# Cross attention: from PE transposes of fp32 probabilities to DMA transposes of fp16 parts, with the rounds reordered

## The chip, the cores and the metric

The kernel runs on one core of one Trainium2 chip. The metric is the device time of one execution in microseconds, as the median of a few executions. Before the change it is 784.06 us (three runs, 782.31 to 785.9).

## The reference

Two layers of a decoder over x of shape 2 x 256 x 512, all in float32, six blocks with a layer norm after each. Only the fifth block, the cross attention of layer 1, is changed:

```
q = rmsnorm((x @ wq.T)   as 32 heads of 128) * q_norm_w         # 2 x 256 queries
k = rmsnorm((ctx @ wk.T) as  8 heads of 128) * k_norm_w         # 2 x 512 keys
v = (ctx @ wv.T)         as  8 heads of 128
scores = q @ k.T / sqrt(128) + mask        # query head h uses key/value head h // 4
attn   = softmax(scores);  out = (attn @ v) @ wo.T
x      = layernorm(x + out)
```

Ahead of it stand a masked GEMM, a fake-quantized product with the context, a dense layer with cluster selection, and a self attention of 32 heads of 16; behind it a mixture of experts.

## The kernel before, in words

Every engine has one program written out by hand, in order, and the engines meet through counting semaphores; nothing is scheduled by a planner. TensorE is kept near float32 precision by splitting each operand into a high and a low part of type float32r and adding three products (`product`, L1682 to L1686: high x low, low x high, high x high). The high part is a copy by ScalarE, the low part a subtraction by VectorE or GpSimd.

The cross attention runs over 8 groups (one key/value head each) of 8 units (batch b = u // 4, one query head j = u % 4). A unit has 256 queries in two halves q of 128 rows, against 512 keys. The steps of a unit in the kernel before, with their functions and lines:

- PE `unit_scores` (L1684 to L1686 with kl, kh): 2 x 3 matmuls of 512 columns into a bank for each half.
- DVE `scores_max` (L1494): adds the mask, writes the negated scores to `px[k]` in SBUF and keeps the row minimum. Call it MX.
- ACT `scores_exp` (L963): the exponential, with the row sum. Call it EX.
- DVE `probs_norm` (L1501, L1503): reciprocal of the sum, product with the row.
- PE `transpose_unit` (L2029): 2 x 4 transposes of 128 x 128 float32, into banks 2 and 3.
- ACT `probs_high` (L969), DVE `probs_low` (L1509): the two parts of the transposed probabilities.
- PE `unit_output`: 12 matmuls of 256 columns (4 blocks of keys, three products) into bank 4.
- ACT `output_high` (L974), DVE `output_low` (L1514): the two parts of the output of the head.

In the round of unit u, each engine goes through its part of several units, then through the work for the next group: PE does the query projection of the next group (`query_chunk`, rounds 2 to 5, 12 matmuls of 512 columns each), the output projection (`project`, rounds 6, 7 and 0, 1 of the next group, 12 matmuls each) and `transpose_queries` (rounds 4 to 7). ACT does `query_square` (L941, L947), `query_high` (L956) and the high parts of the weights and of keys and values (L826, L923, L928, L934). DVE does `query_sum` (L1470, L1472), `query_rows` (L1477), `query_low` (L1484) and `add_projection` (L1519). GpSimd does the low parts (L603, L612, L617, L622) and `query_power` (L627), which stands between `query_sum` and `query_rows`. SP loads the weights of query and output projection alternately into one staging tile `stg`.

The self attention before it already uses DMA transposes of fp16 parts: ACT L841 and DVE L1349 write the high and low part `phl` (128 x 384 each) and SP transposes 128 x 768 at once into `ptb` (L409), 64 times.

## Time and profile before

| | us |
|---|---|
| median of 3 runs | 784.06 |
| the profiled execution | 781.6 |
| its span | 779.8 |
| PE busy in the span | 711.4 (91%) |
| DVE busy | 594.0 (76%) |
| ACT busy | 477.5 (61%) |
| POOL busy | 331.5 (43%) |

The profiled execution lies 2.5 us below the median. The busy time of an engine is the union of its instructions. In the list of groups the mean of one matmul includes the time in its pipeline; the pace of matmuls is the distance from one start to the next in the timeline, and the same holds, by about 0.1 us, for ACT and DVE. "Idle before" with a releaser names what an engine waited for.

### The profile page before, as it was taken

To read this page: it belongs to the slowest core of one execution; us is meant where nothing else is said; L and a number is where in the kernel's file an instruction comes from. 1 tells how busy PE (TensorE), PEld (TensorE's weight loads), DVE (VectorE), ACT (ScalarE), POOL (GpSimd) and SP (SyncE) were. 2 spreads that over 40 slices of the span, in tenths; PEclk is the share of its full clock that TensorE was granted. 3 is DMA by queue.
4 is the path that set the end of the run, shared out by engine and by line. 5 is a ranking of instruction groups with operands and counts; after the bars stand their busy time and mean duration, and the time that the engine had idled before them with its cause. 6 is when DMAs were issued, how large, how long until landed. Compare 5 with 4: busy or idle time off the path is not lost.

```text
span 779.8 us, 14031 instructions
## 1 busy us (share of the span) xinstructions
PE 711.4 (91%) x4191; PEld 579.3 (74%) x4191; DVE 594.0 (76%) x1531; ACT 477.5 (61%) x995; POOL 331.5 (43%) x322
## 2 busy tenths in 40 slices
PE   5888988888988759899999999999999999999895
PEld 2355866666666547688888888888888888888784
DVE  4778666777777637878879879789788788798866
ACT  2852347778888753677576666676665665766610
POOL 0165985555555354343344145234324341522323
PEclk9889999999999979999999999999999999999998
DMA  8720305344444551030110111011101101030101
GB/s 315 268 109 4 131 8 89 74 87 91 94 84 94 120 127 55 1 108 2 55 55 2 54 54 54 0 54 54 39 15 54 54 0 54 0 108 0 43 2 54
DMA packets 73042, 51.92 MB, mean 67 GB/s; under 512 B 52976, under 2 KB 57584, under 8 KB 73008
## 3 DMA queue, kind: packets, MB, share of 16 engines
q1 hardware_dynamic: 73008, 51.50, 23.6%
q8 instruction: 17, 0.28, 0.2%
q14 instruction: 17, 0.14, 0.1%
HBM read 37.86 MB, written 1.05 MB: 50 GB/s over the span
## 4 chain that ended last, share of the span: by engine, by line
PE 55%; DVE 14%; DMA 9%; ACT 9%; issue 7%; POOL 5%; SPq 1%; DVEq 0%; ACTq 0%; POOLq 0%
PE bank L1684 14%; PE bank L1686 14%; PE bank L1685 14%; DMA ptb<-phl 7%; PE bank L2029 7%; DVE ptl L1509 2%; DMA ctxn<-in_ctx 2%; DVE phl L1349 2%; DVE px L1494 1%; ACT wqh L826 1%; POOL wkl L503 1%; ACT px L963 1%; POOL wvl L508 1%; PE bank L1997 1%; PE bank L1707 1%
## 5 line engine op out<-in xcount | busy, mean ns | idle before, releaser
L963 ACT ACTIVATE px<-px,small 128x512 f32<-128x512 f32 x128 | 91.5, 717 | 121.8 <-DVE small L1494 121.8
L612 POOL TENSOR_TENSOR wol<-stg,woh 128x512 fp32r<-128x512 f32 x32 | 40.4, 1296 | 113.3 <-ACT woh L923 113.3
L1509 DVE TENSOR_TENSOR ptl<-bank,pth 128x512 fp32r<-128x512 f32 x128 | 82.2, 683 | 5.6 <-ACT pth L969 4.5
L627 POOL TENSOR_TENSOR small<-small,half 128x4 f32<-128x4 f32 x32 | 36.1, 1128 | 116.3 <-DVE small L1472 116.3
L1494 DVE CUSTOM_DVE_ANT_0 px<-bank,mk 128x512 f32<-128x512 f32 x128 | 82.9, 682 | 1.6 <-PE bank L1686 1.6
L1684 PE MATMUL bank<-ptl,vh 128*128 128x256 f32 x256 | 74.8, 292 | 5.6 <-DVE ptl L1509 3.7
L1685 PE MATMUL bank<-pth,vl 128*128 128x256 f32 x256 | 72.2, 282 | 0.0
L1686 PE MATMUL bank<-pth,vh 128*128 128x256 f32 x256 | 72.2, 282 | 0.0
L2029 PE MATMUL bank<-cst,px 128*128 128x128 f32 x512 | 70.4, 278 | 1.1 <-DVE px L1503 1.0
L969 ACT ACTIVATE pth<-bank 128x512 fp32r<-128x512 f32 x128 | 69.5, 596 | 1.7 <-PE bank L2029 0.9
L1503 DVE TENSOR_SCALAR px<-px,small 128x512 f32<-128x512 f32 x128 | 62.6, 489 | 4.5
L1383 DVE CUSTOM_DVE_ANT_0 rowp<-bank,bias 128x128 f32<-128x128 f32 (+1 forms) x128 | 40.6, 354 | 30.8 <-PE bank L1870 27.4
L2029 PEld LDWEIGHTS bank<-cst,px 128*128 128x128 f32 x512 | 57.4, 142 | 5.8 <-DVE px L1503 3.1
L834 ACT ACTIVATE rowp<-rowp,nrm 128x128 f32<-128x128 f32 (+1 forms) x128 | 51.9, 450 | 9.2 <-DVE nrm L1383 8.8
L1684 PE MATMUL bank<-kl,qth 128*128 128x512 f32 x128 | 56.2, 439 | 0.6 <-DVE qtl L1484 0.6
L1514 DVE TENSOR_TENSOR otl<-bank,oth 128x256 fp32r<-128x256 f32 x64 | 27.0, 421 | 38.5 <-ACT oth L974 38.1
L1684 PEld LDWEIGHTS bank<-ptl,vh 128*128 128x128 f32 x256 | 48.6, 190 | 8.7 <-issue 7.4
L1349 DVE SCALAR_TENSOR_TENSOR phl<-rowp,phl 128x384 f16<-128x384 f32 x64 | 42.4, 663 | 12.6 <-ACT phl L841 12.1
L1684 PE MATMUL bank<-wql,xth 128*128 128x512 f32 x128 | 51.1, 399 | 0.7 <-ACT yb L941 0.7
L1684 PE MATMUL bank<-wol,oth 128*128 128x512 f32 x128 | 50.4, 394 | 1.0 <-issue 1.0
L1686 PE MATMUL bank<-kh,qth 128*128 128x512 f32 x128 | 50.7, 396 | 0.0
L1685 PE MATMUL bank<-wqh,xtl 128*128 128x512 f32 x128 | 50.5, 395 | 0.0
(248 smaller groups left out, 2097.6 us busy)
## 6 DMA issues: line engine op xcount, KB each, us to landing
stg<-in_wqT SPq DMA_DIRECT2D x8, 1024.0 KB, 5.5
stg<-in_woT SPq DMA_DIRECT2D x8, 1024.0 KB, 5.2
waraw<-in_waT SPq DMA_DIRECT2D x1, 3072.0 KB, 15.4
ctxn<-in_ctx SPq DMA_DIRECT2D x2, 1024.0 KB, 13.8
ctr<-in_ctxT SPq DMA_DIRECT2D x8, 256.0 KB, 2.9
wkraw<-in_wkT SPq DMA_DIRECT2D x1, 2048.0 KB, 7.7
wvraw<-in_wvT SPq DMA_DIRECT2D x1, 2048.0 KB, 8.0
m<-in_m0T SPq DMA_DIRECT2D x2, 512.0 KB, 3.7
```

The source lines that it names most:

```text
L834: act.activation(r, r, ACT.Exp, scale=-1.0, bias=nrm[:, 2 * (u % 2) + q:2 * (u % 2) + q + 1])\
L963: act.activation(px[k][:], px[k][:], ACT.Exp, scale=-1.0, bias=xmx[:, k:k + 1], accum_out=xz[:, k:k + 1]).then_inc(s_exp, 1)
L969: act.activation(pth[:, :, q * P:(q + 1) * P], bank[2 + q][:].rearrange("p (k q) -> p k q", q=P), ACT.Copy).then_inc(p_high, 1)
L1349: dve.scalar_tensor_tensor(phl[:, u % 2, 1, :], r, PSCALE, phl[:, u % 2, 0, :], ALU.mult, ALU.subtract).then_inc(phl_ready, 1)
L1383: dve.tensor_tensor_reduce(rowp[:, u % 2, cols], bank[1 + u % 2][:, cols], bias[:, u // 2 % 2, cols], -1.0, 3e38, ALU.add, ALU.min, nrm[:, ...
L1494: dve.tensor_tensor_reduce(px[k][:], of[:], mk[:, q, :], -1.0, 3e38, ALU.add, ALU.min, xmx[:, k:k + 1]).then_inc(s_max, 1)
L1503: dve.tensor_scalar(px[k][:], px[k][:], xzi[:, k:k + 1], None, ALU.mult).then_inc(p_norm, 1)
L1509: dve.tensor_tensor(ptl[:, :, cols], bank[2 + q][:].rearrange("p (k q) -> p k q", q=P), pth[:, :, cols].bitcast(F32), ALU.subtract).then_i ...
L1684: pe.matmul(into, lh, rl, start=first, stop=False)
L1685: pe.matmul(into, ll, rh, start=False, stop=False)
L1686: return pe.matmul(into, lh, rh, start=False, stop=last)
L2029: ins = pe.transpose(bank[2 + q][:, n * P:(n + 1) * P], px[k][:, n * P:(n + 1) * P], ident)
```

## The change

The probabilities are no longer transposed by PE. ACT writes `px` times the reciprocal of the row sum (times 32768) as fp16 (`rows_high`), DVE the remainder as fp16 (`rows_low`), both into `p16`; SP transposes each half (high and low part, 128 x 1024) by DMA into `pt16`, and `unit_output` waits for both halves. `probs_norm`, `transpose_unit`, `probs_high` and `probs_low` are gone. The values are fp16 parts too, scaled by a factor that comes from their largest magnitude (`values_max`, one reduction of 1024 columns for each of 8 tiles, seven of them inside the self attention at u == 6, then `values_bound`, one small matmul, `values_scale`), so GpSimd has one more instruction for each half group of values, and `output_high` and `output_low` scale back. All scores rotate through banks 0 to 3. In round u, PE does the scores of unit u + 2 first, DVE does `row_scales(u+1)`, `output_low(u-1)`, `rows_low(u+1)` and then `scores_max(u+2)`, and ACT does `output_high(u-1)`, `rows_high(u+1)`, (`query_high`), `scores_exp(u+2)`; the work for the next group comes behind these. The weights have two raw tiles in place of `stg`, and GpSimd's order is another one.

```diff
@@ SP
+            def transpose_parts(g, u):
+                for q in range(2):
+                    sp.wait_ge(r_low, g * 16 + 2 * u + q + 1)
+                    if not (isinstance(g, int) and g * 8 + u < 2):
...
+                        sp.wait_ge(a_done, g * 8 + u - 1)
...
+                    sp.dma_start_transpose(pt16[u % 2][:, q]..., p16[u % 2][:, q]...).then_inc(d_px[2 * (u % 2) + q], 16)
@@ GpSimd
             def values_low(g, b):
+                pool.wait_ge(v_scale, CT + 4)
+                pool.tensor_tensor(vsc[:, b], vf[...], vscale..., ALU.mult).then_inc(vx_split, 1)
+                pool.wait_ge(vx_split, g * 4 + 2 * b + 1)
                 pool.wait_ge(vx_high, g * 2 + b + 1)
+                pool.tensor_tensor(vl[:, b], vsc[:, b], vh[:, b], ALU.subtract).then_inc(vx_split, 1)
+            def pool_group(g, more):
+                if more:
+                    wq_low(g + 1)
                 if not (isinstance(g, int) and g == 0):
                     values_low(g, 1)
-                wo_low(g)
                 if more:
+                    keys_low(g + 1, 0)
                     query_power(g * T + T, 0)
-                    keys_low(g + 1, 0)
                     query_power(g * T + T + 1, 1)
+                wo_low(g, (0, 1))
+                if more:
+                    query_power(g * T + T + 2, 0)
+                wo_low(g, (2, 3))
+                if more:
+                    query_power(g * T + T + 3, 1)
                     values_low(g + 1, 0)
...
                     keys_low(g + 1, 1)
@@ ACT
+            def rows_high(g, u):
+                act.wait_ge(z_inv, 2 * (g * 8 + u) + 2)
+                for q in range(2):
...
+                        act.wait_ge(d_px[k], 16 * (g * 4 + u // 2))
+                    act.activation(p16[u % 2][:, q, 0, :], px[k][:], ACT.Copy, scale=xzi[:, k:k + 1]).then_inc(r_high, 1)
@@ act_group, after output_high(g, u - 1)
+                    if u < 7:
+                        rows_high(g, u + 1)
...
+                    if more and u >= 4:
+                        query_high(g * T + T + u - 4, u - 4)
+                    if u < 6:
                         scores_exp(g, u + 2)
+                    elif more:
+                        scores_exp(g + 1, u - 6)
                     if more and 2 <= u < 6:
                         query_square(g * T + T + u - 2, u % 2)
+                    if u == 0 and not first:
+                        values_high(g, 1)
+                    if more and u == 1:
                         keys_high(g + 1, 0)
+                    if u in (3, 4):
+                        wo_high_half(g, u - 3)
+                    if more and u == 6:
                         values_high(g + 1, 0)
                     if more and u == 7:
                         keys_high(g + 1, 1)
+                    if most and u == 7:
+                        wq_high_parts(g + 2)
@@ DVE
+            def values_max(i):
+                dve.tensor_reduce(vmax[:, bass.ds(i, 1)], vf[:, bass.ds(i, 1), :], AX_X, ALU.max, apply_absolute_value=True).then_inc(v_scale, 1)
+            def row_scales(g, u):
+                dve.wait_ge(s_exp, g * 16 + 2 * u + 2)
+                dve.tensor_scalar(xzs[:, s], xz[:, s], 1.0 / PSCALE, None, ALU.mult).then_inc(z_inv, 1)
+                dve.wait_ge(z_inv, 2 * (g * 8 + u) + 1)
+                dve.reciprocal(xzi[:, s], xzs[:, s]).then_inc(z_inv, 1)
+            def rows_low(g, u):
+                for q in range(2):
+                    dve.wait_ge(r_high, g * 16 + 2 * u + q + 1)
+                    dve.scalar_tensor_tensor(p16[u % 2][:, q, 1, :], px[k][:], xzi[:, k:k + 1], p16[u % 2][:, q, 0, :],
+                                             ALU.mult, ALU.subtract).then_inc(r_low, 1)
@@ dve_group: row_scales(u+1), output_low(u-1), rows_low(u+1), scores_max(u+2), then
+                    if more and 3 <= u < 7:
                         query_sum(g * T + T + u - 3, (u - 3) % 2)
...
                     if more and u >= 4:
                         query_low(g * T + T + u - 4, u - 4)
+                    if more and 3 <= u < 7:
+                        query_rows(g * T + T + u - 3, (u - 3) % 2)
+                    if u < 2 and not first:
+                        add_projection(g * T - 2 + u, 2 + u)
+                    if u == 6:
+                        add_projection(g * T, 0)
+                    if u == 7 and more:
+                        add_projection(g * T + 1, 1)
@@ PE: pe_group
                 for u in range(8):
+                    if more and u >= 4:
+                        transpose_queries(g * T + T + u - 4, u % 2)
+                    if u < 6:
+                        unit_scores(g, u + 2)
                     elif more:
+                        unit_scores(g + 1, u - 6)
+                    if u < 2 and not first:
+                        project(g * T - 2 + u, 2 + u, g - 1)
                     if more and 2 <= u < 6:
                         query_chunk(g * T + T + u - 2, u - 2, range(C), g + 1)
                     if u >= 6:
                         project(g * T + u - 6, u - 6, g)
                         unit_output(g, u)
```

## Rows read from the trace of the kernel before

**Rows 1.** Stretches (PE, PEld, DVE, ACT, POOL busy; clock, DMA share, GB/s): one group.
```profile
502.00:554.00 52.00, 51.84 (x310) 45.16 (x310) 42.95 (x103) 32.68 (x72) 20.29 (x16) 1.00 0.12 40
```

**Rows 2.** Timeline of POOL: the same instruction one group apart.
```profile
393.77 5.04 POOL L612 TENSOR_TENSOR wol<-stg,woh 128x512 fp32r<-128x512 f32 x4 [15.32 <-ACT woh L923]
...
447.91 5.04 POOL L612 TENSOR_TENSOR wol<-stg,woh 128x512 fp32r<-128x512 f32 x4 [15.23 <-ACT woh L923]
```

**Rows 3.** Timeline of PE (start, duration): what begins each part of a round.
```profile
507.84 0.28 PE L1684 MATMUL bank<-ptl,vh 128*128 128x256 f32 x1
...
509.28 1.04 PE L2029 MATMUL bank<-cst,px 128*128 128x128 f32 x8
510.07 0.47 PE L1684 MATMUL bank<-kl,qth 128*128 128x512 f32 x1
...
516.19 1.04 PE L2029 MATMUL bank<-cst,px 128*128 128x128 f32 x8
```

**Rows 4.** Timeline of ACT and DVE: one round of the last group.
```profile
722.23 0.72 ACT L963 ACTIVATE px<-px,small 128x512 f32<-128x512 f32 x1 [1.48 <-DVE small L1494]
...
723.66 0.61 ACT L1039 ACTIVATE wbh<-wbraw 128x512 fp32r<-128x512 f32 x1
724.18 0.36 ACT L974 ACTIVATE oth<-bank 128x256 fp32r<-128x256 f32 x1
724.44 1.06 ACT L969 ACTIVATE pth<-bank 128x512 fp32r<-128x512 f32 x2
726.98 0.72 ACT L963 ACTIVATE px<-px,small 128x512 f32<-128x512 f32 x1 [1.48 <-DVE small L1494]
...
725.05 1.29 DVE L1509 TENSOR_TENSOR ptl<-bank,pth 128x512 fp32r<-128x512 f32 x2
726.26 0.68 DVE L1494 CUSTOM_DVE_ANT_0 px<-bank,mk 128x512 f32<-128x512 f32 x1
```

**Rows 5.** Groups by shape: count, busy us, mean ns (nearest kin of new work).
```profile
L923 ACT ACTIVATE woh<-stg 128x1024 fp32r<-128x1024 f32 x16 | 16.1, 1045 | 0.2 <-DMA stg<-in_woT 0.2
...
L941 ACT ACTIVATE yb<-bank 128x512 f32<-128x512 f32 x32 | 18.5, 578 | 7.2 <-PE bank L1686 7.2
...
L857 ACT ACTIVATE kf<-bank,nrm 128x512 f32 x12 | 8.1, 679 | 0.2
...
L1120 DVE TENSOR_REDUCE msum<-m 128x32 f32<-128x1024 int32 x2 | 2.4, 1220 | 4.1 <-DMA m<-in_m0T 4.0
```

**Rows 6.** Lines L1349, L1477, L1393: duration ns, minimum/median/maximum.
```profile
L1349 DVE SCALAR_TENSOR_TENSOR phl<-rowp,phl x64: 553/558/1245, 114.2 to 282.3; 128x384 f16<-128x384 f32 x64
...
L1477 DVE TENSOR_TENSOR yb<-yb,small x32: 679/688/1616, 312.1 to 694.0; 128x512 f32<-128x512 f32 x32
...
L1393 DVE TENSOR_SCALAR nrm<-nrm x16: 170/170/621, 117.9 to 271.8; 128x4 f32<-128x4 f32 x16
```

**Rows 7.** Timeline of POOL and DVE: a power, the low parts behind it, DVE beside them.
```profile
326.88 1.14 POOL L627 TENSOR_TENSOR small<-small,half 128x4 f32<-128x4 f32 x1 [7.86 <-DVE small L1472]
327.85 5.46 POOL L603 TENSOR_TENSOR wql<-stg,wqh 128x512 fp32r<-128x512 f32 x4
...
328.05 1.62 DVE L1477 TENSOR_TENSOR yb<-yb,small 128x512 f32<-128x512 f32 x1
...
121.91 1.27 POOL L486 TENSOR_TENSOR ctl<-ctr,cth 128x512 fp32r<-128x512 f32 x1 [0.37 <-ACT cth L783]
...
122.58 0.62 DVE L1393 TENSOR_SCALAR nrm<-nrm 128x4 f32<-128x4 f32 x1
```

**Rows 8.** The DMA transposes: median us to landing; ns on SP's queue.
```profile
ptb<-phl SPq DMA_TRANSPOSE x64, 2.7
...
L409 SPq DMA_TRANSPOSE ptb<-phl x64: 1209/1212/1991, 114.8 to 283.0; - x64
```

**Rows 9.** Where the stage ends: last maxima (DVE), last output copy (ACT).
```profile
731.62 0.69 DVE L1494 CUSTOM_DVE_ANT_0 px<-bank,mk 128x512 f32<-128x512 f32 x1
...
743.01 0.38 ACT L974 ACTIVATE oth<-bank 128x256 fp32r<-128x256 f32 x1 [2.98 <-PE bank L1686]
```

More of the change, by code:

```diff
@@ new lines, in sp_group @@
+            def sp_group(g, more, most):
+                first = isinstance(g, int) and g == 0
+                for u in range(8):
+                    if u < 7:
+                        transpose_parts(g, u + 1)
+                    elif more:
+                        transpose_parts(g + 1, 0)
+                    if u == 2:
+                        if not first:
+                            sp.wait_ge(o_done, g * T)
+                        sp.dma_start(woraw[:], wo_g[:, bass.ds(g * J, J), :]).then_inc(d_wo, 16)
+                    if u == 6 and most:
+                        sp.wait_ge(q_done, g * T + 2 * T)
+                        sp.dma_start(wqraw[:], wq_g[:, :, bass.ds(g * D + 2 * D, D)]).then_inc(d_wq, 16)
+                    if u == 6 and more and not most:
+                        sp.wait_ge(q_done, T * G)
+                        sp.dma_start(wbraw[:], wbT.rearrange("(c p) n -> p c n", p=P)).then_inc(d_wb, 16)
@@ L1415, in dve_body @@
                         key_rows(u // 2 - 1)
+                    if u == 6 and not first:
+                        values_max(i - 1)
                     if u == 7:
@@ L1530, in _ @@
             query_rows(2, 0)
-            probs_norm(0, 0)
+            query_sum(3, 1)
+            row_scales(0, 0)
+            query_rows(3, 1)
+            rows_low(0, 0)
             scores_max(0, 1)
@@ L1542, in dve_group @@
                 for u in range(8):
-                    if not more and 0 < u < 7:
-                        probs_norm(g, u + 1)
-                    if u == 1 and not first:
-                        add_projection(g * T - 2, 2)
-                    if u == 2 and not first:
-                        add_projection(g * T - 1, 3)
-                    if u == 7:
-                        add_projection(g * T, 0)
-                    if u == 0 and not first:
-                        add_projection(g * T - 3, 1)
+                    if u < 7:
+                        row_scales(g, u + 1)
+                    elif more:
+                        row_scales(g + 1, 0)
                     if u:
@@ L2011, in unit_scores @@
                         pe.wait_ge(s_max, g * 16 + 2 * u + q - 3)
-                    elif ahead:
-                        pe.wait_ge(q_raw, G * T)
-                    elif not first:
-                        pe.wait_ge(s_max, g * 16 + 2 * u + q - 1)
                     cols = slice(q * P, (q + 1) * P)
-                    to = bank[NEXT_BANK[q] if second else (SPARE if ahead and u % 2 else 0) + q]
-                    product(to[:], qth[:, b, j, cols], qtl[:, b, j, cols], kh[:, b, :], kl[:, b, :], True, True)\
-                        .then_inc(s_done, 1)
@@ L2021, in transpose_unit @@
[L2021 to L2030 removed]
+                    product(bank[2 * (u % 2) + q][:], qth[:, b, j, cols], qtl[:, b, j, cols], kh[:, b, :], kl[:, b, :],
+                            True, True).then_inc(s_done, 1)
```

303 lines of the change are left out of this document (128 added, 175 removed).

## The prediction

> **What bounds the kernel now.** I read the stretches first. In a steady group of the cross attention PE is busy 51.84 of 52 us at full granted clock, DVE 42.95, ACT 32.68, POOL 20.29 [rows 1]: PE bounds it, and all else has room. The same instruction of POOL comes back after 447.91 - 393.77 = 54.14 us [rows 2]; that is the period of a group. The timeline of PE shows of what it consists: outputs 507.84 to 509.28 = 1.44, eight transposes 509.28 to 510.07 = 0.79 (up to 1.0 in other rounds), and from one set of transposes to the next 516.19 - 509.28 = 6.91, in a round that has query transposes too [rows 3].
>
> Then I read the timeline of ACT and DVE where PE does not bind, in the last group. From EX to EX it is 726.98 - 722.23 = 4.75, and the chain that makes it is closed: EX of both halves 1.43 (722.23 to 723.66), one weight copy 0.52, output copy 0.26, the high part of the first half 0.60 plus a hop of 0.03, both low parts on DVE 725.05 to 726.26 = 1.21, MX with its hop 0.72 [rows 4]. These add up to 4.77. ACT cannot begin the next EX before DVE has gone through both low parts and one MX, and DVE cannot begin the low parts before ACT has done its other work: a loop of ACT and DVE in series, hidden in the first seven groups by PE's 6.8 us a round. This loop is what I price in the new order.
>
> **The change, part by part.**
>
> *PE.* Per group 8 transposes of a unit go: 8 x (0.79 to 1.0) = 6.3 to 8, so 54.1 becomes about 46.6. If fp16 products of 256 columns run faster than now (0.12 from start to start, 1.44/12) it is less still; I take no gain, and at the most, all of 96 x 0.12 = 11.5 gone, PE would be at 35. It makes no difference as long as another engine is above 46.6.
>
> *The new loop.* The dependences keep their shape: EX(u+2) waits for MX(u+2), which stands on DVE behind `rows_low(u+1)`, which waits for `rows_high(u+1)`, which stands on ACT behind everything of the round before. New durations: `rows_high` reads 128 x 512 from SBUF with an operand per partition, as EX does, 0.72 (PE's PSUM copy was 0.60). `rows_low` is a SCALAR_TENSOR_TENSOR over two SBUF tiles; at 384 columns it takes 0.553 [rows 6], at 1.03 ns a column 0.69 at 512, 1.38 for both halves (bounds: 1.21 as now, 1.5 if all of it scales with columns). The output copy gets a scale from memory: PSUM copies take 0.679 with one and 0.578 without [rows 5], so 0.26 becomes 0.35. With A for ACT's other work the round is 1.43 + A + 0.35 + 0.76 + 1.38 + 0.73 = 4.65 + A, against 4.25 + A before.
>
> A from the pace of ACT: a 512-column copy 0.52 [rows 4], with a scale 0.62, half a weight 0.95 (less 0.1, [rows 5]), query copy and square 0.60 + 0.54. Rounds 0 to 7: 0.62, 0.52, 1.14, 2.09, 2.09, 1.14, 0.62, 2.42. `query_high` stands now before EX and lies in ACT's wait for MX: nothing. The loop through ACT alone is 8 x 4.65 + 10.6 = 47.8.
>
> *DVE's side.* `rows_high` also waits for `row_scales` (0.37 + hop), which is first on DVE but behind the query work of the round before. From the end of the first MX: second MX 0.53, `query_sum` 0.79, power on POOL 1.14 and hops 0.1 (`query_low` 0.61 lies in it), `query_rows` 0.60, in round 6 `add_projection` 0.60, `row_scales` 0.40. `row_scales` is thus ready at 3.6 in rounds 3 to 5 and 4.2 in round 6; ACT is ready at 3.9, 3.9, 3.0, 2.4. Round 5 gains 0.7, round 6 1.8: 50.3 us a group. Everything so far is what happens without any quarrel between DVE and POOL.
>
> *POOL against DVE.* `query_rows` takes 0.68 alone, but 1.62 where `wql` follows the power at once [rows 6, 7]: POOL began at 327.85, DVE at 328.05, and DVE ended 0.55 after POOL's first 1.27. I read it as a lock: an instruction of DVE with two SBUF inputs waits to the end of POOL's two-input instruction. L1349, of the same kind as `rows_low`, goes from 0.553 to 1.245 [rows 6]. Before, two of four `query_rows` met it and the low parts could not, since they read PSUM. Now (a) in rounds 4, 5 and 6 the power is followed at once by ready work, `wo_low`, `wo_low` and the new scaling of values: 0.95 each, of which 0.35 is hidden in round 4: +2.4 or so; (b) in round 7 `wql`, four in a chain of 1.27 each, runs while `rows_low` starts: first half waits 0.9, then POOL's waiting one goes first and the second half waits 0.8: +1.75; (c) in rounds 0 and 1 the low parts of values and keys overlap it by 0.2 each. Period 55.0.
> (d) The first step of `row_scales` is a TENSOR_SCALAR on two columns. One of four columns was held too, 0.62 for 0.17, beside POOL's `ctl` [rows 7]. In rounds 4, 5 and 6 it stands directly behind `query_rows` (in 6 one addition later), when POOL has just got the second two-input instruction: +1.1, +1.1, +0.5. Period 57.7.
> I take (a) to (c) whole and half of (d): 56.3. The ends for the range are 50.3 and 57.7.
>
> The Trainium skill (SBUF — State Buffer, "Who interferes with whom") says that the pair of ports is held for the whole instruction by whichever of GpSimd and VectorE starts first, and that `tensor_scalar` in a two-port mode takes part as well as two-input instructions. By that rule (d) counts in full and the period is 57.7; the trace agrees for the 1.62 us row, and for (d) has a single case.
>
> *DMA.* 128 transposes of 1024 columns; 768 take 2.7 to land, 1.21 on SP's queue [rows 8]. Scaled, 3.6 and 1.6; the second of a pair lands some 5.2 after the first low part is ready (both ends: 2.7 if nothing scales and they overlap, 7.2 fully in series). Between `rows_low(u)` and `unit_output(u)` lies a whole round of 6 to 8 us, and ACT needs the output only at the end of the next one. No cost. Behind SP's wait stand only later transposes and two weight loads a group, each needed more than a round later. Priced at -0 to +1 a group.
>
> *PE's other waits.* `transpose_queries` now stands first in rounds 4 to 7 and waits for `query_rows` of the round before, some 3 to 4 us after the end of the first MX. PE stands still for 2 to 3 us there, but a round of 7 to 8.5 has room for PE's 6.0: output(u) ends about 2.9 us after the next MX, and ACT asks later. No cost; if PE ran at the lower clock behind such stalls it might add 1.
>
> *Start, end, self attention.* In the first group `query_square(3)`, `values_high` and `query_rows(3)` stand ahead of the second unit; I reckon 5 us lost there, 3.5 of it made good since rounds 1 and 2 are short of work: +1.5 (0 to 4). The last group has no query work and is bound by the loop already now: six rounds at 0.4 more, 2 us of lock with `wol` and `wbl`, and 1.6 because it saves less against a full period than the present one does: +6 (+4 without the lock). From the last MX to the last output copy it is 743.01 - 732.3 = 10.7 now [rows 9]; new: row scales and high part 3.1, DMA 5.7, products 1.5, the same within 0.5. `values_max`: eight reductions at 1.22 [rows 5], seven of them at a place where DVE waits about 1 us for PE in the self attention: +1.5 (0 to 8).
>
> **The sum.** Seven full periods: 7 x (56.3 - 54.14) = 15.1, start 1.5, last group 6, maxima 1.5: +24. From the profiled execution 781.6 + 24 = 805.6; this execution is 2.5 below the median of the runs, so the timed median should be 784.1 + 24 = 808. The break-even is P = 52.9.
>
> **Rivals.**
> 1. *The lock hardly bites, and the kernel is faster.* P = 50.3: 7 x -3.84 = -26.9, + 1.5 + 4 + 1.5 = -20: 764. For it: four of the meetings depend on phases that I know to 0.2 us only. Against: the 1.62 row is the same meeting. It decides below P = 52.9.
> 2. *PE stays the bound.* P = 46.6: -52.8 + 7 = -46: 738. For it: DVE and ACT have 9 and 19 us of room in rows 1. Against: shares of busy time say nothing of a series; ACT would have to start EX without waiting for DVE.
> 3. *Full lock on the row scales* (d): P = 57.7: 24.9 + 9 = +34: 818. For it one row, and no case where a tiny TENSOR_SCALAR passed beside POOL.
> 4. *The DMA transposes bind.* If a pair needed more than about 8.5 us to land, output, its copy and PE's next round would follow it; at 10 us a pair, 64 pairs, the stage would take 640 us, some 225 more: about 1010. Against: 2.7 us [rows 8].
>
> **How the numbers follow.** Forecast with half of (d) 0.38, full lock 0.24, lock hardly bites 0.18, PE the bound 0.04, DMA 0.03; 0.13 for outcomes between 764 and 800. The range 766 to 828 goes from the first rival to the full lock with 10 us for the start, `values_max` and `rows_low` at 1.5; it leaves out the two rare cases, half of the first rival and 0.04 above. The forecast's own range is 798 to 820. Within 0.5% (3.9 us), about what a measurement can tell from no change, I put 0.06; faster 0.25 (the first two rivals and 0.03 between); slower 0.69.
>
> **What would show it.** In the profile after: PE under 88% busy in steady groups and no PE transposes of px; ACT's largest wait still EX for DVE's MX, about 2.5 us a time; `rows_low` with a median near 0.69 and a maximum over 1.6, `query_rows` with a mean over 1.3; group period 55 to 58; `pt16` landing in under 4 us. A period below 53, `rows_low` without long cases, or PE above 95% busy would prove me wrong; so would long waits of PE for `pt16`.

## The result and the profile after

The changed kernel takes 820.16 us (median of 4 runs, 818.49 to 822.93) against 784.98 us beside it (4 runs, 782.31 to 788.33): a ratio of 1.045, 95% interval 1.040 to 1.050. The profiled execution of it took 822.93, with a span of 821.1 us; before it was 781.6 and 779.8. So the two profiles lie further apart (41.3 us) than the medians (35.2).

In the views PE is TensorE, DVE VectorE, ACT ScalarE, POOL GpSimd and SPq SyncE's DMA queue. EX is the exponential of a unit, as before; "after" is the changed kernel, and "before" the one without the change.

I measure the stage by one event, the start of EX on ScalarE for each unit. Group by group (the first EX of a unit 0 to the next; group 7 to its last EX) the timelines of ACT give:

```
                first EX  g0     g1     g2     g3     g4     g5     g6     g7     last EX
before          320.53    52.76  54.14  54.14  54.14  54.16  54.16  52.54  35.17  731.74
after           323.51    59.51  57.01  57.46  57.72  57.54  57.21  57.05  46.48  773.49
```

The steady period, the time of one group, went from 54.15 to 57.4 (mean of groups 1 to 5). PE no longer fills it. The stretches of one whole group, before and after (columns as in [rows 1]):

```profile
481.57:535.71 54.14, 53.98 (x322) 47.01 (x322) 44.50 (x109) 34.85 (x76) 20.28 (x17) 1.00 0.11 39
```

```profile
497.49:555.21 57.72, 50.02 (x257) 39.06 (x256) 45.26 (x93) 37.96 (x76) 22.98 (x18) 0.94 0.51 109
```

PE falls from 99.7% to 86.7% of the group; DVE is hardly busier than before (45.26 against 44.50, and that with the lock in it), and no engine is full. That is what a chain over several engines looks like. The grouped lines of after name its links (line, engine, operation, tiles and shapes | busy us, mean ns | idle us just before it and what ended it):

```profile
L993 ACT ACTIVATE px<-px,small 128x512 f32<-128x512 f32 x128 | 91.5, 716 | 102.0 <-DVE small L1553 101.8
L1567 DVE SCALAR_TENSOR_TENSOR p<-px,small,p 128x512 f16<-128x512 f32 x128 | 108.5, 888 | 15.5 <-ACT p L1002 10.4
L1002 ACT ACTIVATE p<-px,small 128x512 f16<-128x512 f32 x128 | 85.0, 712 | 43.4 <-DVE small L1561 43.2
...
L2055 PE MATMUL bank<-cst,yb 128*128 128x128 f32 x128 | 24.2, 319 | 59.9 <-DVE yb L1535 54.2
L1535 DVE TENSOR_TENSOR yb<-yb,small 128x512 f32<-128x512 f32 x32 | 44.4, 1388 | 26.9 <-POOL small L654 26.9
```

Read them as one circle: ACT's EX (L993) stands idle 101.8 us for the maxima (L1553), the low parts (L1567) for ACT's high part (L1002), and this for the row scales (L1561). The size of such a wait is not yet a cost. In the kernel before, ACT waited for the maxima even longer, and it was hidden behind PE:

```profile
L963 ACT ACTIVATE px<-px,small 128x512 f32<-128x512 f32 x128 | 91.5, 717 | 121.8 <-DVE small L1494 121.8
```

`query_rows` (L1535) needs 1388 ns in the mean where [rows 6] had a median of 688. The durations by line (minimum/median/maximum, ns) show that two more kinds of instruction are held, the low parts and the two-column TENSOR_SCALAR (L1559), the first step of `row_scales`:

```profile
L1567 DVE SCALAR_TENSOR_TENSOR p<-px,small,p x128: 737/751/1779, 333.1 to 777.3; 128x512 f16<-128x512 f32 x128
L1535 DVE TENSOR_TENSOR yb<-yb,small x32: 691/1523/1761, 314.0 to 729.5; 128x512 f32<-128x512 f32 x32
L1559 DVE TENSOR_SCALAR small<-small x64: 159/170/1249, 330.5 to 775.0; 128x2 f32<-128x2 f32 x64
```

And this is one of the meetings on the timelines of POOL, DVE and ACT (from the end of round 5 of group 3 into round 6):

```profile
549.19 2.94 POOL L635 TENSOR_TENSOR wol<-woraw,woh 128x512 fp32r<-128x512 f32 x2
```

```profile
549.26 1.75 DVE L1535 TENSOR_TENSOR yb<-yb,small 128x512 f32<-128x512 f32 x1 [0.53 <-POOL small L654]
550.93 1.24 DVE L1559 TENSOR_SCALAR small<-small 128x2 f32<-128x2 f32 x1
552.20 0.17 DVE L1561 RECIPROCAL small<-small 128x2 f32<-128x2 f32 x1
...
553.15 1.42 DVE L1567 SCALAR_TENSOR_TENSOR p<-px,small,p 128x512 f16<-128x512 f32 x2 [0.41 <-ACT p L1002]
```

```profile
552.40 1.33 ACT L1002 ACTIVATE p<-px,small 128x512 f16<-128x512 f32 x2 [2.62 <-DVE small L1561]
553.64 0.57 ACT L986 ACTIVATE qth<-bank 128x512 fp32r<-128x512 f32 x1
555.21 0.73 ACT L993 ACTIVATE px<-px,small 128x512 f32<-128x512 f32 x1 [1.00 <-DVE small L1553]
```

`query_rows` begins 0.07 behind the first `wol`, ends 1.75 later; the two-column TENSOR_SCALAR behind it ends with the second `wol`, after 1.24 us; ACT has meanwhile stood idle 2.62 us. The DMA transposes are not in the circle; they land in 3.1 to 3.2 us (last column: median us):

```profile
pta<-p SPq DMA_TRANSPOSE x64, 3.2
ptb<-p SPq DMA_TRANSPOSE x64, 3.1
```

### The profile page after: what moved, and what is told of

Same layout as the page of the kernel before. It is cut to its first block, busy times and chain, and to the rows that moved or that the text cites. A ratio compares the mean times of both kernels' runs of the same rounds, so it can differ in the third digit from the quotient of the medians.

```text
span 821.1 us, 13426 instructions
## 1 busy us (share of the span) xinstructions
PE 680.9 (83%) x3680; PEld 515.7 (63%) x3680; DVE 607.2 (74%) x1416; ACT 500.4 (61%) x995; POOL 352.9 (43%) x338
## 4 chain that ended last, share of the span: by engine, by line
issue 29%; DVE 17%; PE 16%; ACT 14%; POOL 13%; DMA 9%; SPq 1%; DVEq 1%; ACTq 1%; POOLq 0%
DMA ptb<-phl 7%; POOL wol L635 4%; DVE p L1567 4%; PE bank L1737 4%; PE bank L1739 3%; PE bank L1738 3%; POOL small L654 3%; ACT px L993 2%; ACT p L1002 2%; DVE px L1553 2%; PE bank L1760 2%; DVE phl L1382 1%; POOL wkl L526 1%; DVE yb L1535 1%; ACT wqh L855 1%
## 5 line engine op out<-in xcount | busy, mean ns | idle before, releaser
L993 ACT ACTIVATE px<-px,small 128x512 f32<-128x512 f32 x128 | 91.5, 716 | 102.0 <-DVE small L1553 101.8
L1567 DVE SCALAR_TENSOR_TENSOR p<-px,small,p 128x512 f16<-128x512 f32 x128 | 108.5, 888 | 15.5 <-ACT p L1002 10.4
L1002 ACT ACTIVATE p<-px,small 128x512 f16<-128x512 f32 x128 | 85.0, 712 | 43.4 <-DVE small L1561 43.2
L1553 DVE CUSTOM_DVE_ANT_0 px<-bank,mk 128x512 f32<-128x512 f32 x128 | 83.1, 683 | 2.1 <-PE bank L1739 2.1
L2055 PE MATMUL bank<-cst,yb 128*128 128x128 f32 x128 | 24.2, 319 | 59.9 <-DVE yb L1535 54.2
L1535 DVE TENSOR_TENSOR yb<-yb,small 128x512 f32<-128x512 f32 x32 | 44.4, 1388 | 26.9 <-POOL small L654 26.9
L1572 DVE SCALAR_TENSOR_TENSOR otl<-bank,small,oth 128x256 fp32r<-128x256 f32 x64 | 30.6, 478 | 37.6 <-ACT oth L1006 37.6
L1738 PE MATMUL bank<-kh,qtl 128*128 128x512 f32 x128 | 55.7, 435 | 0.0
L635 POOL TENSOR_TENSOR wol<-woraw,woh 128x512 fp32r<-128x512 f32 x32 | 46.3, 1468 | 20.2 <-ACT woh L951 20.2
L1738 PE MATMUL bank<-woh,otl 128*128 128x512 f32 x128 | 51.4, 402 | 0.0
L1739 PE MATMUL bank<-woh,oth 128*128 128x512 f32 x128 | 51.1, 399 | 0.0
L1739 PE MATMUL bank<-wqh,xth 128*128 128x512 f32 x128 | 50.9, 398 | 0.0
```

The costliest lines, as they stand in the source:

```text
L635: pool.tensor_tensor(wol[:, j, :], woraw[:, j, :], woh[:, j, :].bitcast(F32), ALU.subtract)\
L993: act.activation(px[k][:], px[k][:], ACT.Exp, scale=-1.0, bias=xmx[:, k:k + 1], accum_out=xz[:, k:k + 1]).then_inc(s_exp, 1)
L1002: act.activation(p16[u % 2][:, q, 0, :], px[k][:], ACT.Copy, scale=xzi[:, k:k + 1]).then_inc(r_high, 1)
L1535: dve.tensor_tensor(y, y, qpw[:, 4 * slot:4 * slot + 4].unsqueeze(2).broadcast_to([P, J, HD]), ALU.mult)\
L1553: dve.tensor_tensor_reduce(px[k][:], bank[k][:], mk[:, q, :], -1.0, 3e38, ALU.add, ALU.min, xmx[:, k:k + 1]).then_inc(s_max, 1)
L1567: dve.scalar_tensor_tensor(p16[u % 2][:, q, 1, :], px[k][:], xzi[:, k:k + 1], p16[u % 2][:, q, 0, :], ALU.mult, ALU.subtract).then_inc(r_l ...
```

## The experiments

All medians are of 4 or more runs, beside runs of the kernel before on the same chip (medians of 784.98 to 786.43 in the five sets). The last three columns are from the one profiled execution of each: "period" is the mean of groups 1 to 5, worked out as in the table above, "first interval" the time from the first EX of the stage to that of the second unit, "g7" the last group.

```
                       median   ratio to before (95%)      period  first interval  g7
after                  820.16   1.045 (1.040 to 1.050)     57.4    11.67           46.48
e1_max_first           799.43   1.018 (1.011 to 1.025)     54.7    11.67           40.85
e2_reciprocal          803.70   1.025 (1.018 to 1.032)     54.6    11.67           45.27
e3_no_low_weights      774.84   0.987 (0.979 to 0.994)     50.6    11.66           43.17
e4_split_transposes    839.57   1.070 (1.062 to 1.078)     59.2    11.67           48.24
e5_first_reciprocal    793.39   1.009 (1.006 to 1.011)     53.4     9.88           41.94
e6_gpsimd_placed       773.12   0.982 (0.979 to 0.984)     51.2     9.88           41.56
e7_start               820.96   1.045 (1.043 to 1.047)     57.3     9.87           44.88
e8_scores_first        819.99   1.045 (1.042 to 1.049)     57.1    11.67           45.12
e9_loads_early         750.49   0.953 (0.949 to 0.957)     47.8     9.89           37.79
e10_max_before_output  758.42   0.963 (0.959 to 0.967)     49.2     9.88           40.04
e11_placed_alone       801.70   1.019 (1.014 to 1.023)     54.0    11.68           44.28
e12_low_first          801.39   1.018 (1.012 to 1.024)     54.6     9.88           43.01
```

### The lock: what holds VectorE

**The two-column TENSOR_SCALAR.**

```diff
-                dve.tensor_scalar(xzs[:, s], xz[:, s], 1.0 / PSCALE, None, ALU.mult).then_inc(z_inv, 1)
+                dve.reciprocal(xzs[:, s], xz[:, s]).then_inc(z_inv, 1)
...
-                dve.reciprocal(xzi[:, s], xzs[:, s]).then_inc(z_inv, 1)
+                dve.reciprocal(xzi[:, s], xz[:, s]).then_inc(z_inv, 1)
```

> The first step of the row scales, a TENSOR_SCALAR on two columns, becomes a RECIPROCAL on the same two columns, so the number of instructions stays; the probabilities lose their factor of 32768 and the output is smaller by it. Theory (the lock between VectorE and GpSimd holds the two-column TENSOR_SCALAR, 1.24, 1.24 and 0.53 us in a group instead of 0.17, and a RECIPROCAL is not held): 2.5 us a group go, the period becomes 55.2, the median 820 - 7 x 2.5 = 802. Rival A (any VectorE instruction that comes right behind query_rows is late there, for a reason that lies in the queue): no change, 820. Rival B (the delay is hidden, since ScalarE waits for something else next): the RECIPROCAL takes 0.16 us everywhere and the time still stays within 4 us of 820.

803.70, period 54.6: 2.8 us a group, 16.5 in all, against 18 expected. The first line is that instruction as RECIPROCAL, the other `query_rows`, as late as ever:

```profile
L1559 DVE RECIPROCAL small<-small x64: 150/158/168, 331.3 to 756.0; 128x2 f32<-128x2 f32 x64
L1535 DVE TENSOR_TENSOR yb<-yb,small x32: 691/1522/1754, 314.8 to 711.7; 128x512 f32<-128x512 f32 x32
```

The same place in the queue, the same two columns, beside the same work of POOL: 168 ns at most instead of 1249. So it is the kind of instruction that is held, not the place; both rivals fall, the second because the time went with it.

**The whole lock.** GpSimd's low parts of the weights become fills, and its work on the values is cut to one column.

```diff
-                    pool.tensor_tensor(wol[:, j, :], woraw[:, j, :], woh[:, j, :].bitcast(F32), ALU.subtract)\
-                        .then_inc(wo_split, 1)
+                    pool.memset(wol[:, j, :].bitcast(F32), 0.0).then_inc(wo_split, 1)
...
```

> GpSimd's long two-input instructions leave the stage: the low parts of wo, and of wq from the second group on, become fills with zero, and the scaled values and their low parts are done on one column of each block from the second group on. The keys' low parts and the powers stay. It gives the price of the lock as a whole. Theory (loop without any lock 50.3 us a group, 57.7 with all of it): 820 - 7 x 7.4 - 2 for the last group = 766, and rows_low, query_rows and the two-column TENSOR_SCALAR at 0.74, 0.69 and 0.17 nearly everywhere. Rival A (the long cases are not in the path): 815 to 820. Rival B (a fill with zero holds VectorE as well): the long cases stay, shorter by the ratio of the fill's duration to 1.27, and the time falls by less, to 780 to 800.

Period 50.6 against 50.3 expected; the median 774.8 is 9 over the 766. In the profiles groups 1 to 6 gained some 6.75 us each instead of 7.4 and group 0 only 3.7, and after's profiled execution lies 2.8 above its median; the last group gained more than the 2 expected (46.48 to 43.17). The lock costs 57.4 - 50.6 = 6.8 us a group. GpSimd also has less work here, but that is no rival: in after it stood waiting for VectorE ahead of 31 of its 32 powers, so its amount of work held none of them up. The means of `rows_low` and `query_rows` fall to 767 and 744 ns (from 888 and 1388). Rival B did not come, since a fill does not hold `query_rows` (POOL, then DVE):

```profile
519.46 0.99 POOL L640 MEMSET wol<- 128x512 f32 x2
```

```profile
519.54 0.69 DVE L1540 TENSOR_TENSOR yb<-yb,small 128x512 f32<-128x512 f32 x1 [0.53 <-POOL small L659]
520.15 0.32 DVE L1564 TENSOR_SCALAR small<-small 128x2 f32<-128x2 f32 x1
```

**GpSimd placed differently, nothing left out.** Before each long job GpSimd waits until VectorE has just done `query_rows` or the low parts.

```diff
+            def after_low(g, u):
+                pool.wait_ge(r_low, g * 16 + 2 * u + 2)
...
+            def after_rows(n):
+                pool.wait_ge(q_norm, n + 1)
...
                 if more:
-                    wq_low(g + 1)
+                    wq_low(g + 1, (0, 1))
+                    after_low(g, 1)
+                    wq_low(g + 1, (2, 3))
...
                     query_power(g * T + T + 1, 1)
+                    after_rows(g * T + T + 1)
                 wo_low(g, (0, 1))
```

> On the changed kernel, GpSimd alone: its long jobs start behind query_rows or behind rows_low as in e6_gpsimd_placed, nothing is left out, and VectorE's order and its TENSOR_SCALAR stay. Theory (the lock bites where the engines' two-input work meets; behind query_rows VectorE has here only 1 to 1.5 us until the low parts, and the TENSOR_SCALAR stands in it): (b) and (c) go, (a) goes, (d) and new meetings with the low parts stay, period about 54 to 55.5, median 800 to 806. Rival A (it frees as much as leaving the work out, period 50.6): 776 to 782. Rival B (delayed weights cost as much as the lock did): 815 or over.

801.7, period 54.0: as the theory had it. Placement alone gets half of the lock back, the other half moves to new meetings: in a steady group three pairs of low parts are now late (2.25, 2.54 and 2.62 us for a pair that takes 1.42 alone), where after had two (3.30 and 1.69).

### The order: maxima behind the low parts

```diff
+                    if u < 6:
+                        scores_max(g, u + 2)
+                    elif more:
+                        scores_max(g + 1, u - 6)
                     if u < 7:
                         rows_low(g, u + 1)
...
-                    if u < 6:
-                        scores_max(g, u + 2)
...
```

> VectorE does the maxima of unit u+2 ahead of the low parts of unit u+1; nothing else changes. Theory (a series loop of ScalarE and VectorE sets the period, because the maxima stand behind the low parts): the two low parts, 1.42 us a round, leave the loop, and so does the lock on them; the loop falls under PE's need of about 46.6 us a group, PE becomes the bound again at 47 to 49 us, and the median comes to 738 to 752. Rival A (PE waits for the DMA transposes, through the products): the low parts and their transposes come 1.06 us later in each round, so the time stays at 820 or grows by up to 8. Rival B (it is VectorE's own amount of work together with its lock against GpSimd, not the order): the same work in the same number of instructions, 810 to 822.

799.43: 21 us faster, where I had expected 68 to 82. ACT's waiting of 101.8 us for the maxima is nearly all gone:

```profile
L993 ACT ACTIVATE px<-px,small 128x512 f32<-128x512 f32 x128 | 91.2, 715 | 9.1 <-DVE small L1553 9.1
```

So the loop was there and is open. Part of the waiting has moved instead of going: in groups 1 to 5 ACT's wait for the row scales rises from 5.3 to 8.1 us a group, and its waits for PE (ahead of the output copy and the query copy) from 1.8 to 7.0. And the rounds with query work did not get shorter. From EX to EX in group 3 they read:

```
after         8.21 8.88 5.24 5.38 5.81 6.67 9.08 8.45
e1_max_first  7.82 5.44 6.52 4.42 5.52 7.86 8.33 9.35
```

What binds there, by the trace, is DVE's own row of work in series with PE. In e1 from one `otl` (532.91) to the next (542.36) DVE is idle only for PE's scores and for the power (DVE's timeline, from the second maximum on):

```profile
535.39 0.69 DVE L1553 CUSTOM_DVE_ANT_0 px<-bank,mk 128x512 f32<-128x512 f32 x1 [0.58 <-PE bank L1739]
...
536.01 1.41 DVE L1567 SCALAR_TENSOR_TENSOR p<-px,small,p 128x512 f16<-128x512 f32 x2
537.33 0.68 DVE L1528 TENSOR_REDUCE small<-sqj 128x4 f32<-128x512 f32 x1
538.05 0.17 DVE L1530 TENSOR_SCALAR small<-small 128x4 f32<-128x4 f32 x1
538.12 0.68 DVE L1542 TENSOR_TENSOR qtl<-bank,qth 128x512 fp32r<-128x512 f32 x1
539.34 1.75 DVE L1535 TENSOR_TENSOR yb<-yb,small 128x512 f32<-128x512 f32 x1 [0.53 <-POOL small L654]
541.00 1.24 DVE L1559 TENSOR_SCALAR small<-small 128x2 f32<-128x2 f32 x1
```

The 799 lies in neither range; the theory was right on the wait and Rival B on what holds the rounds with query work. The next run was to tell how much of the rest was the held TENSOR_SCALAR:

```diff
-                dve.tensor_scalar(xzs[:, s], xz[:, s], 1.0 / PSCALE, None, ALU.mult).then_inc(z_inv, 1)
-                dve.wait_ge(z_inv, 2 * (g * 8 + u) + 1)
-                dve.reciprocal(xzi[:, s], xzs[:, s]).then_inc(z_inv, 1)
+                dve.reciprocal(xzi[:, s], xz[:, s]).then_inc(z_inv, 2)
...
             query_power(1, 1)
-            values_low(0, 0)
             query_power(2, 0)
             query_power(3, 1)
+            values_low(0, 0)
```

> Three edits on the changed kernel: maxima ahead of the low parts (as in e1_max_first); the row scales are a single RECIPROCAL, the probabilities keep no factor 32768 and the output's factor is adapted; at the stage's start GpSimd takes the powers of queries 2 and 3 ahead of the values' low parts. Theory (with the maxima first, VectorE's own row of work sets the rounds with query work, 7.9 to 9.4 us each in e1_max_first with 3.5 us a group of it in the held TENSOR_SCALAR): the period falls from 54.6 to 55.3 to about 50.5, the first interval from 11.7 to 8, and the median from 799.4 to about 762. Rival (the rounds are held by PE, whose query transposes wait for query_rows and then run at the lower clock): the TENSOR_SCALAR's time turns into waiting for PE and the median stays above 785.

793.39, only 6 faster: a miss, and the trace favours the rival's reason. Now that EX hardly waits for the maxima, PE's query transposes, which stand ahead of the scores and wait for `query_rows`, set the round (first line PE, the other DVE):

```profile
530.06 0.66 PE L2053 MATMUL bank<-cst,yb 128*128 128x128 f32 x4 [2.14 <-DVE yb L1535]
```

```profile
531.69 0.69 DVE L1553 CUSTOM_DVE_ANT_0 px<-bank,mk 128x512 f32<-128x512 f32 x1 [1.23 <-PE bank L1737]
```

What VectorE saved in the TENSOR_SCALAR it stands idle for the scores: in groups 1 to 5 this wait of its maxima rises from 0.9 us a group in e1 to 3.2. That PE's order sets the round is read from the trace; no run changed it alone on this kernel.

**The same wait of PE, in the kernel as changed.**

```diff
+                    if u < 6:
+                        unit_scores(g, u + 2)
+                    elif more:
+                        unit_scores(g + 1, u - 6)
                     if more and u >= 4:
                         transpose_queries(g * T + T + u - 4, u % 2)
...
```

> On the changed kernel, on PE alone: the query transposes stand behind the scores of unit u+2 instead of ahead of them. My prediction had priced their waiting for query_rows at nothing. Theory (it costs where the scores come late, 0.44 us for a maximum and 1.05 for the query copy in one round, and PE runs the scores at half clock behind the stall): 0.4 to 1 us a group, median 813 to 817. Rival (no cost, as predicted): within 2 of 820.

819.99: no cost, the rival (and the prediction) was right. In groups 1 to 5 the seventh interval, 8.55 to 9.08 in after, is 8.55, but the time does not show it. As long as the loop and the lock are there, the wait lies beside them. That it binds once they are open is what e5 suggests.

### Towards a version that is faster

**Order, reciprocal, placement and scores first together** (the diffs above in one kernel).

> On e5_first_reciprocal: GpSimd starts each long two-input job at a point from which VectorE has some 2 us of work without two SBUF inputs (low parts of wo and the values behind query_rows, those of wq, values and keys behind rows_low), with no work left out; and PE takes the query transposes behind the scores of unit u+2 instead of ahead of them. Theory (lock between the two engines, 4 to 5 us a group still in e5, and about 1.3 us a group of VectorE's waiting for scores): the period falls to 46.6 to 48, which PE sets, query_rows and rows_low are 0.69 and 0.74 nearly everywhere, median 738 to 748. Rival (GpSimd's work comes too late for PE when it waits so long, the weights above all): PE waits for wql, wol or vl and the median stays at 755 or over.

773.12, ratio 0.982 to before: faster than e5 and, by 1.8%, than the kernel before, but short of 738 to 748. (Its profiled execution lies 6.3 above its median and has two long groups, 53.45 and 51.70, so the period of 51.2 is too high.) Two rounds of a group stayed at 7.4 to 7.8. PE shows why in one of them, and the load of `wo` in the chain that ended last:

```profile
484.27 0.50 PE L1750 MATMUL bank<-wol,oth 128*128 128x512 f32 x1 [1.73 <-POOL wol L635]
```

```profile
PE bank L1750 8%; DMA ptb<-phl 8%; PE bank L1752 7%; PE bank L1751 7%; DMA woraw<-in_woT 6%; DVE p L1580 6%; SPq L446 5%; DMA wqraw<-in_wqT 5%; DVE px L1568 3%; PE bank L1773 2%; DMA ctxn<-in_ctx 2%; DVE phl L1397 2%; POOL wkl L526 1%; ACT 
```

The rival, late weights, is what these show; the next run tests it.

**Loads ahead of the transposes, low parts of wo a round earlier.**

```diff
                 for u in range(8):
-                    if u < 7:
-                        transpose_parts(g, u + 1)
-                    elif more:
-                        transpose_parts(g + 1, 0)
                     if u == 2:
...
+                    if u < 7:
+                        transpose_parts(g, u + 1)
+                    elif more:
+                        transpose_parts(g + 1, 0)
...
                     query_power(g * T + T, 0)
-                    query_power(g * T + T + 1, 1)
-                    after_rows(g * T + T + 1)
+                    after_rows(g * T + T)
                 wo_low(g, (0, 1))
```

> On e6_gpsimd_placed: SyncE issues the loads of wo and wq ahead of the transposes of the same round instead of behind them, and GpSimd makes the low parts of wo one round earlier, behind query_rows 0 and 1. Theory (two rounds of 7.6 us in e6 come from these weights: ScalarE waits for wo's load, PE waits 1.73 us for wol ahead of the first projection and runs on at the lower clock): both rounds fall to about 6.5, the period from 50.2 to 48, the median from 773 to 758. Rival (the two rounds are held by the order of ScalarE and VectorE, maxima behind the output's low part behind the output's copy): the waits for the weights go, the rounds stay above 7.2 and the median above 768.

750.49, 22.6 us under e6, ratio 0.953 (0.949 to 0.957) to before. The waits of e6 for the weights are gone from the steady groups, which fits late weights as the rest; the two edits were made together, and how much each gives is not shown. The period is 47.8, the two rounds 6.3 and 6.7, and PE is the bound again, at 97% and full granted clock:

```profile
516.38:564.21 47.83, 46.45 (x258) 36.59 (x257) 36.88 (x85) 37.77 (x77) 21.15 (x18) 1.00 0.60 132
```

Its 46.45 is the 46.6 that the prediction gave PE's work.

**Maxima also ahead of the output's low part.** In `dve_group` the call of `output_low` moves behind that of `scores_max`.

> On e9_loads_early: VectorE does the maxima of unit u+2 also ahead of the output's low part, which waits for ScalarE's copy of PE's output. Theory (the maxima are then held by nothing but PE's scores): another 1 to 8 us off, since PE's own 46 us a group is near. Rival (PE's next output waits for the low part that is now later, it has one bank): 0 to 10 us more than e9.

758.42: 8 slower, the rival's side. PE's wait for `otl` ahead of the projections grew from 4.0 to 10.0 us in all.

**The first edit taken out of the best version.** The opposite of the diff of e1_max_first.

> e9_loads_early with the one edit of e1_max_first undone: VectorE does the low parts of unit u+1 ahead of the maxima of unit u+2 again. In e1_max_first this edit alone gave a third of what I had expected, since rounds with query work were then held by VectorE's own row. Theory (with lock, TENSOR_SCALAR and late weights gone the series loop is what is left, and the order decides): the rounds with little query work stay at 5.2 to 5.8, those of 6.3 to 6.7 grow to 7 or more, the period goes from 47.8 to 51 to 53.5 and the median from 750.5 to between 775 and 790. Rival (the order never mattered much; lock and late weights were the whole loss): within 6 of 750.5.

801.39, 51 us slower, more than the theory had (775 to 790). ACT again waits for the maxima, 117.5 us, and the low parts meet GpSimd's placed work (`wql` at 502.50, `wol` at 527.88). DVE's pairs of low parts, 1.42 where they meet nothing, and one of ACT's waits:

```profile
504.00 2.23 DVE L1580 SCALAR_TENSOR_TENSOR p<-px,small,p 128x512 f16<-128x512 f32 x2
...
528.80 2.62 DVE L1580 SCALAR_TENSOR_TENSOR p<-px,small,p 128x512 f16<-128x512 f32 x2
```

```profile
506.87 0.72 ACT L1008 ACTIVATE px<-px,small 128x512 f32<-128x512 f32 x1 [2.29 <-DVE small L1568]
```

The order is worth 21 us in the kernel as changed and 51 in the best one. Not all of the 51 is the loop: GpSimd's work was placed for the other order, and beyond 1.42 each the pairs of low parts lose 4.0 us a group here against 1.2 in e9. By these numbers I estimate that up to 2.8 of the 6.8 us between the two periods, some 20 of the 51, are the lock come back. The rest is still more than e1 gave, where other waits stood beside the loop.

### The DMA transposes and the start

**Twice as many transposes.**

```diff
-                    sp.dma_start_transpose(pt16[u % 2][:, q].rearrange("p a k i -> p (a k) i"),
-                                           p16[u % 2][:, q].rearrange("p a k -> p (a k)"))\
-                        .then_inc(d_px[2 * (u % 2) + q], 16)
+                    for a in range(2):
+                        sp.dma_start_transpose(pt16[u % 2][:, q, a], p16[u % 2][:, q, a])\
+                            .then_inc(d_px[2 * (u % 2) + q], 16)
```

> Each DMA transpose of high and low parts together becomes two of half the size: 256 in the stage in place of 128. It tests whether the way over the DMA queue binds anywhere. Theory (nothing waits for the transposes, PE's largest waits are for query_rows): the issue on SyncE's queue rises from 2.7 to 4.8 us a unit, below the shortest round of 5.2, and the median stays within 4 of 820. Rival (the transposes are the hidden bound, as in the prediction's fourth rival): two more issues of 1.2 us a round make the time grow by over 20 us.

839.57, 19 slower: my expectation missed, and nearly the rival's size came, mostly by another mechanism. The period grew by 1.8, nearly all in one round, from 6.7 to 8.4. SyncE's queue and ACT, same group:

```profile
529.47 5.25 SPq L447 DMA_TRANSPOSE ptb<-p  x4
534.99 0.39 SPq L460 DMA_DIRECT2D woraw<-in_woT  x1
```

```profile
540.42 1.06 ACT L951 ACTIVATE woh<-woraw 128x1024 fp32r<-128x1024 f32 x1 [1.59 <-DMA woraw<-in_woT]
```

The products do not wait for long there (0.6 us at most ahead of any in a steady group); the load of `wo` does, in the queue behind four transposes of 1.31 us each, and ACT waits for it 1.59 us ahead of the output copy. That accounts for the 1.8 us a group (some 12 us); spans differ by 15.9, medians by 19.4. The rest of the spans lies in the last group (1.8) and behind its last EX (2.3). There PE does wait for the transposes: 12 waits of 17.0 us in the whole run, 11.0 of them from group 7 on, against two of 3.2 in after. How much of the rest they make is not shown.

**Start and maxima of the values.**

```diff
-                dve.tensor_reduce(vmax[:, bass.ds(i, 1)], vf[:, bass.ds(i, 1), :], AX_X
+                dve.tensor_reduce(vmax[:, bass.ds(i, 1)], vf[:, bass.ds(i, 1), 0:8], AX_X
```

and the powers of queries 2 and 3 ahead of `values_low(0, 0)`.

> On the changed kernel: each values_max reads 8 columns instead of 1024, and at the stage's start GpSimd takes the powers of queries 2 and 3 ahead of the values' low parts. The two show at different places. Theory (the eight maxima cost 3.0 us ahead of the first scores' maximum, and the first interval of 11.67 us is a wait of VectorE for a power behind the values' low part, which waits for ScalarE): first EX at 320.5 instead of 323.5, first interval about 8, median 820 - 3 - 3.5 = 813.5. Rival A (the maxima cost nothing, something else in the parts before made the 3.0): first EX stays at 323. Rival B (the start's loss is made good in later rounds): the interval shrinks, the end of the first group does not move.

The first interval falls from 11.67 to 9.87 (I had said 8), the maxima from 1212 to 154 ns each, and the median, for which I had said 813.5, is 820.96: no gain. The first EX came at 324.4, no earlier than after's 323.5. Over the runs with the changed kernel's unaltered maxima it lay anywhere from 321.0 to 329.3, so Rival A is favoured: the maxima cost nothing that can be seen, though 3 us could hide in that scatter of 8. Group 0 is 1.5 us shorter and group 7 1.6, yet the median does not move: below what it can tell.

## Why the prediction was right, and where its terms were off

The forecast was 808 (805.6 for the profiled execution, which took 822.9); the third rival, full lock, gave 818 and is what happened. The forecast's mechanism is the measured one, and its main terms missed on the same side, so it is not right by luck, only too small. That the rival's 818 lies within 3 of the median is in part luck: its period was right, but its other terms came to 9 where the profile has 18.6, and for the profiled execution it gives 815.6.

- **PE leaves the bound, a loop of ACT and DVE takes its place: right.** ACT's wait for the maxima, 101.8 us in 65 times (1.6 a time, not 2.5), falls to 9.1 by the order alone (e1).
- **`rows_low` 0.69: measured 0.74,** the pair 1.42 to 1.45 (said 1.38; bounds 1.21 to 1.5). `rows_high` 0.71 (said 0.72). The TENSOR_SCALAR and RECIPROCAL 0.37: right.
- **(a), (b), (c): right.** `query_rows` 1.75, 1.75, 1.52; the pair of low parts in round 7 3.30 against 1.42, so 1.88 (said 1.75); those in rounds 0 and 1 1.45 and 1.69, so 0.3 (said 0.4). In e11, with GpSimd's work elsewhere, `query_rows` has a mean of 744 ns and 3.30 has become 2.25.
- **(d) taken at half: this is the term of the period that was off.** The held TENSOR_SCALAR counts in full, 1.24, 1.24 and 0.53; e2 puts 2.8 us a group on it, and the predicted P of 57.7 is the measured 57.4. With one row for it and none against, half was no compromise between two ends but a third value that nothing supported. The Trainium skill ("SBUF — State Buffer", section "Who interferes with whom") says that `tensor_scalar` can enter a two-port mode and then contends with GpSimd, the later of the two being blocked in full. The runs agree with it, with 1249 ns for two columns; the RECIPROCAL in its place took 168 at most.
- **No lock 50.3: measured 50.6** in e3. The working that adds up the loop round by round holds to 0.3 us.
- **PE's waits at no cost: right for this kernel** (e8); for one without the loop the trace of e5 speaks against it.
- **DMA: right, with one thing overlooked.** Landing 3.1 to 3.2 (said 3.6), a median of 1.23 on the queue (said 1.6, scaled from 1.21), and PE waits for them only twice, 3.2 us in all, both in the last group. "Two weight loads a group, each needed more than a round later" was thinner than I thought: with 2.5 us more a unit on the queue (5.25 for 2.71) ACT waits for `wo` (e4), and e9, which takes the waits for weights away, is 22.6 us under e6.
- **fp16 products:** 0.11 from start to start against 0.12 of [rows 3]; no gain taken, 1 us of 54.
- **Start +1.5: measured 3.5** (group 0 is 2.1 over the steady period, before it was 1.4 under its own), within its bounds. The interval of 11.67 holds it: `query_rows(2)` waited 4.91 for a power that stood behind `values_low(0, 0)`.
- **Last group +6: measured 12.6,** the largest mis-sized term. Of it 11.3 are in group 7 and 1.3 in what group 6 no longer saves. The last two intervals are 7.93 and 7.90 against 4.75 and 4.76: I had overlooked that the halves of `woh` (1.04 each) now fall into the same rounds as `wbh`, with 0.92 of waiting for the load, and that both `wol` and `wbl` then meet the low parts (pairs of 2.26 and 3.27). Some 1.5 of it is scatter: e7 and e8 have the same last group and take 44.88 and 45.12 for it, not 46.48.
- **Maxima +1.5 and tail 0:** the parts before ended 3.0 later, which e7 does not put on the maxima, and which is less than the scatter of the profiles there; it stays open. Tail -0.5.

The sum for the profiled execution: 7 x 3.24 = 22.7 (said 15.1), 3.5, 12.6, 3.0, -0.5: 41.3, the difference of the spans. Against the 24.1 of the forecast, 7.6 of what was missing is the period, 6.6 the last group, 2.0 the start. The first rival (764) and the second (738) were what the kernel could have been: e3 came to 775 and e9 to 750.

## What to carry to other kernels

Where PE has hidden a chain over two other engines, price that chain round by round before PE is relieved; it comes out within a few tenths of a microsecond, and the shares of busy time do not show it. Moving one independent step out of such a loop (here the maxima ahead of the low parts) is worth little as long as something of nearly equal length stands beside it and more once that is gone (21 and 51 us), so judge the edits together. Place GpSimd's two-input work beside VectorE's instructions that read PSUM, which it does not hold here (maxima 693 ns at most, query low parts 691, output low parts 486), and try loads ahead of transposes in a shared DMA queue, which was part of e9.

## What the runs showed of the hardware

- A VectorE TENSOR_SCALAR over 128x2 waits out GpSimd's 128x512 TENSOR_TENSOR like a two-input instruction: 1249 ns where it takes 159 to 170 alone. A RECIPROCAL over the same 128x2 is never late (168 at most). GpSimd pays as well: the pair of `wol` in the meeting above took 2.94 us, the one at 768.13 in the last group 2.49.
- Behind a stall of 2.38 us PE ran the six score products at 0.43 us from start to start instead of 0.23; the stretches before and behind it (columns as above, granted clock third from the end) show the lower level, 1.2 GHz:

```profile
544.00:550.00 6.00, 4.68 (x27) 3.47 (x25) 4.95 (x11) 4.75 (x10) 1.78 (x2) 1.00 0.47 87
551.60:554.30 2.70, 2.70 (x8) 2.15 (x7) 2.26 (x5) 1.81 (x3) 0.54 (x1) 0.50 0.00 0
```

- A GpSimd fill of 128x512 takes 525 ns. `query_rows` beside it took the 0.69 it takes alone, the two-column TENSOR_SCALAR 0.32 instead of 0.17, where a subtraction made it 1.24.
